# A perceiver layer with routed experts: GpSimd's warming gather moved ahead of the normalised rows

**Trace summary.** One profiled execution on the slowest core, in us unless ns is written; L12 is line 12 of the kernel. 1 busy time (PEld: TensorE's weight loads), 2 busy tenths in 40 slices (PEclk: granted clock), 3 DMA queues, 4 the chain that ended last, 5 costly groups with the idle time before them and its releaser, 6 DMA issues.

```text
span 626.9 us, 10864 instructions
## 1 busy us (share of the span) xinstructions
PE 604.3 (96%) x4049; PEld 517.7 (83%) x4049; DVE 459.5 (73%) x812; ACT 336.0 (54%) x604; POOL 266.0 (42%) x321
## 2 busy tenths in 40 slices
PE   8999999899999999998999998999999999999995
PEld 7889988898889988996676776888888888888884
DVE  4877688866977698768898966876867667676851
ACT  4547523673257423562867672665564747565550
POOL 4317920684147531695454533134242433324222
PEclk9999999999999999999999989999999999999999
DMA  8988887899869836872000494899999999999642
GB/s 288 334 302 229 274 314 198 226 278 298 301 178 291 236 86 188 226 208 68 2 2 2 159 396 160 315 322 346 330 331 357 316 356 328 355 328 357 237 151 84
DMA packets 66147, 152.89 MB, mean 244 GB/s; under 512 B 7648, under 2 KB 47968, under 8 KB 55200
## 3 DMA queue, kind: packets, MB, share of 16 engines
q1 hardware_dynamic: 61728, 146.04, 69.8%
q0 software_dynamic: 4368, 6.16, 5.0%
HBM read 121.91 MB, written 31.59 MB: 245 GB/s over the span
## 4 chain that ended last, share of the span: by engine, by line
PE 76%; DVE 9%; POOL 6%; ACT 3%; issue 3%; DMA 2%; POOLq 0%; DVEq 0%; ACTq 0%
PE psum L1719 19%; PE psum L1326 14%; PE psum L1451 13%; PE psum L1736 12%; PE psum L1491 9%; POOL wide_low L610 4%; PE psum L1401 2%; DVE head_max L990 2%; DVE region_a L995 1%; POOL wide_high L608 1%; PE psum L1367 1%; PE psum L1331 1%; PE psum L1594 1%; PE psum L1534 1%; DMA region_w<-sums_by_token,tokens 1%
## 5 line engine op out<-in xcount | busy, mean ns | idle before, releaser
L704 ACT ACTIVATE wide_high<-region_a 128x1024 fp32r<-128x1024 f32 (+1 forms) x108 | 107.7, 998 | 95.4 <-PE psum L1719 95.4
L1156 DVE TENSOR_TENSOR wide_low<-region_a,wide_high 128x1024 fp32r<-128x1024 f32 x92 | 112.2, 1222 | 57.9 <-ACT wide_high L704 57.9
L610 POOL TENSOR_TENSOR wide_low<-region_a,wide_high 128x512 fp32r<-128x512 f32 x64 | 82.4, 1289 | 18.3 <-ACT wide_high L704 14.2
L1736 PE MATMUL psum<-region_a,region_w 128*128 128x256 f32 x368 | 83.3, 379 | 0.0
L1491 PE MATMUL psum<-turned_high,wide_low 128*128 128x256 f32 x256 | 79.7, 311 | 2.4 <-DVE turned_low L1067 1.6
L1719 PE MATMUL psum<-wide_low,turned_high 128*128 128x512 f32 x184 | 77.9, 424 | 0.2 <-DVE turned_high L1258 0.2
L1736 PEld LDWEIGHTS psum<-region_a,region_w 128*128 128x128 f32 x368 | 69.7, 190 | 10.2
L1719 PE MATMUL psum<-wide_high,turned_low 128*128 128x512 f32 x184 | 72.4, 393 | 0.0
L1491 PE MATMUL psum<-turned_high,wide_high 128*128 128x256 f32 x256 | 72.2, 282 | 0.0
L1491 PE MATMUL psum<-turned_low,wide_high 128*128 128x256 f32 x256 | 72.2, 282 | 0.0
L1719 PE MATMUL psum<-wide_high,turned_high 128*128 128x512 f32 x184 | 72.1, 392 | 0.0
(11 more groups left out here) (230 smaller groups left out, 1241.9 us busy)
## 6 DMA issues: line engine op xcount, KB each, us to landing
region_a<-turned_up SPq DMA_DIRECT2D x23, 2048.0 KB, 10.1
region_a<-turned_down SPq DMA_DIRECT2D x23, 1024.0 KB, 7.5
region_a<-ctx_dram SPq DMA_DIRECT2D x16, 1024.0 KB, 9.1
turned_up<-region_w SPq DMA_DIRECT2D x64, 256.0 KB, 4.0
region_w<-L_ffn_wg_dram SPq DMA_DIRECT2D x16, 512.0 KB, 6.1
region_w<-L_ffn_wu_dram SPq DMA_DIRECT2D x16, 512.0 KB, 6.2
region_w<-L_ffn_wd_dram SPq DMA_DIRECT2D x16, 512.0 KB, 5.8
turned_down<-region_w SPq DMA_DIRECT2D x32, 256.0 KB, 3.9
```

The source lines that it names most:

```text
L610: nc.gpsimd.tensor_tensor(val_lo[:, g % 4], ctx_sb[n][:, g * PAIR:(g + 1) * PAIR, :], val_hi[:, g % 4].bitcast(F32), ALU.subtract).then_in ...
L704: return nc.scalar.activation(dst, src, ACT.Copy)
L1156: nc.vector.tensor_tensor(w_lo[:, k % RING], group_of(k), w_hi[:, k % RING].bitcast(F32), ALU.subtract).then_inc(low_ready, 1)
L1736: last = nc.tensor.matmul(to[:, 0:D], hidT[n][:, ic * P:(ic + 1) * P], rows, start=ic == 0, stop=ic == IC - 1)
```

**Old kernel.**

| what | value |
|---|---|
| median of 3 runs | 628.83 us |
| profiled execution, its own time | 628.76 us |
| its span | 626.9 us |
| mean granted clock of TensorE | 0.993 |
| PE busy | 604.3 us (96%) |
| DVE busy | 459.5 us (73%) |
| ACT busy | 336.0 us (54%) |
| POOL busy | 266.0 us (42%) |
| chain that ended last | PE 76%, DVE 9%, POOL 6%, ACT 3%, issue 3%, DMA 2% |

**Computes.**

```python
x = x + xattn(layernorm(x), ctx)          # scores, softmax over 4096 keys, w2 on [x, output]
x = x + local_attn(layernorm(x))          # windows of 64, 16 heads of 16
x_flat = layernorm(x).reshape(-1, 256)    # 1024 tokens
logits = x_flat @ gate_w.T
top_v, top_i = top_k(logits, 2)
probs = softmax(top_v)
for e in range(8):
    hidden = silu(x_flat @ wg[e].T) * (x_flat @ wu[e].T)       # 1024 inner columns
    acc = acc + combine[e][:, None] * (hidden @ wd[e].T)
x = x + acc
```

**Patch.** The warming gather moves ahead of GpSimd's normalised rows. It now reads the turned weights in DRAM, seen as rows of 256 (it takes rows 1024 to 1151 of them), and waits for all weight stores in place of the stores of rows and zeros. It still writes the tile `xg[3]`. The waits for the stored rows and zeros now stand behind it, ahead of the first real gather. GpSimd's multiplication of `behind` by `rstd` no longer has the wait for stored rows ahead of it.

```diff
+            for n in range(2):
+                pool.wait_ge(w_stored[n], 16 * QUADS * E * NMAT // 2 + FIRST)
+            pool.indirect_dma_start(out=xg[AHEAD - 1], out_offset=None, in_=up_dram.rearrange("e d (a n) -> (e d a) n", n=D),
+                                    in_offset=bass.IndirectOffsetOnAxis(ap=spare_i[:, 0:1], axis=0)).then_inc(spare_gathered, 16)
             for s in range(2):
                 pool.wait_ge(rstd3_ready, s + 1)
                 for t in range(*LAST_ROWS[s]):
...
-            pool.wait_ge(rows_stored, 16 * DUOS)
-            pool.wait_ge(zero_stored, 32)
-            pool.wait_ge(w_turned, E * NMAT * STEPS)
-            pool.indirect_dma_start(out=xg[AHEAD - 1], out_offset=None, in_=x3_dram,
-                                    in_offset=bass.IndirectOffsetOnAxis(ap=spare_i[:, 0:1], axis=0)).then_inc(spare_gathered, 16)
             pool.wait_ge(rstd3_ready, len(LAST_ROWS))
             pool.wait_ge(behind_ready, 1)
             nc.gpsimd.tensor_tensor(behind[:, :], behind[:, :], rstd[:, :], ALU.mult).then_inc(behind_scaled, 1)
             pool.wait_ge(spare_gathered, 16)
+            pool.wait_ge(zero_stored, 32)
+            pool.wait_ge(rows_stored, 16 * DUOS)
             pool.wait_ge(tokens_ready, 1)
             for j in range(AHEAD):
                 gather_rows(j)
```

**Outcome.** Change in run time: -0.46%.

| | before | changed |
|---|---|---|
| median | 629.94 us (13 runs, 628.46 to 631.97) | 627.24 us (13 runs, 626.30 to 630.14) |
| ratio to before | | 0.9954, 95% interval 0.9939 to 0.9969 |
| profiled execution | 628.76 us, span 626.9 | 627.06 us, span 625.2 |
| mean granted clock of TensorE | 0.993 | 0.991 |

The kernel became 0.46% faster by the ratio, which is 2.9 us of 629.94 (interval 2.0 to 3.8); the two medians differ by 2.70 us. The busy totals hardly move (PE 604.3 and 604.4 us), so what was won is waiting.

The account below looks back on a forecast made before the run. The prediction took the start of the expert stage, held by the warming gather, as the bound: the real gather starts 2.2 us earlier, VectorE's low parts leave 1.95, so 628.83 - 1.95 = 626.9 us, range 625.8 to 629.2.

Parts of the forecast that it names:

- The warming gather, not the token list, sets the start.: Start of expert stage: tokens ready at 381.09 us, but the warming gather releases GpSimd's first real gather at 383.38.
- The stored rows are there about 4 us ahead of the tokens, so their wait costs nothing in its new place.: GpSimd ahead of the first real gather: stored rows ready by 377.11 us, so waiting for them there adds nothing.
- The warming gather fits GpSimd's gap of 1.41 us.: GpSimd ahead of the normalised rows: the gather needs 1.25 us of idle time; rows slip a few tenths at most.
- The gather's start, 381.2 us, and landing, 384.3.: First real gather on GpSimd: starts at about 381.2 us, 2.2 us earlier, and lands at about 384.3.
- VectorE's own work on the low parts: VectorE ahead of splitting turned rows: two low parts keep it busy until 385.04 us, leaving 1.95 of 2.2 us.
- 628.83 - 1.95 = 626.9 us.: Whole kernel: TensorE is the chain behind the split, nearly without gaps, so the 1.95 us shift reaches the end.
- The strongest way to no gain: First real gather: warming wears off or was not order; takes about 5.9 us, kernel about 629.4; no separate chance given.

**Why the prediction was right, and where a term was mis-sized.**

The main cause of the measured gain: GpSimd's first real gather of expert rows waited for a warming gather to land, not for the token list. With only that wait postponed, and nothing moved, the kernel took 626.81 us against 630.65 for the kernel before beside it (ratio 0.9948); with the whole change it took 627.24 against 629.94 (ratio 0.9954).

- **"The warming gather, not the token list, sets the start."** Right. In the changed kernel the first real gather is released by the token list. From the end of the token list to VectorE's first split of turned rows it took 5.93 us before and 4.11 after. Changing only what the warming gather reads, with the waits ahead of the first real gather kept, left 6.02 us and a time of 629.63 us beside 630.27 for the kernel before.
- **"The stored rows are there about 4 us ahead of the tokens, so their wait costs nothing in its new place."** Right. With the waits for stored rows put back ahead of the gate's multiplication, the kernel took 626.82 us (ratio 0.9947), and the tokens still released the first real gather.
- **"The warming gather fits GpSimd's gap of 1.41 us."** Right: the rows behind it slipped by 0.08 us. The place was not even needed; with the gather behind those rows the kernel took 626.75 us (ratio 0.9955).
- **The gather's start, 381.2 us, and landing, 384.3.** Both came later than forecast: GpSimd began at 381.93, 0.8 us after the tokens, because between the release and the gather's first record stand 0.72 us of issue that the sum left out. The gather landed at 384.72, TensorE's turns took from 384.76 to 385.21, and VectorE's split began at 385.24. VectorE's own work on the low parts, forecast as the last thing ahead of the split, ended at 385.13: the turned rows came last, by 0.1 us. So 1.78 us came instead of 1.95, in this pair of profiles. (With only the wait postponed the gather started 0.28 us after the tokens, and there VectorE was last, as forecast.)
- **"628.83 - 1.95 = 626.9 us."** The time came out at 627.24. The gain, 2.7 us by the medians and 2.9 by the ratio (interval 2.0 to 3.8), was larger than 1.95. The step that was off in size is the last one, which counts the wait alone and starts from 628.83 us, the median of 3 executions, of which the profiled one took 628.76. That the time is met within 0.4 us is partly luck: the start was 1.1 us below the later median of 629.94, and the gain was forecast 0.8 us too small, and the two cancel in good part. The usual execution of the kernel before is slower: 31 of its 63 timed ones were above 630 us. A second profile of it, at 630.97 us, had the same wait (5.98 us from the token list to the first split) but showed TensorE at half clock from 388.5 to 391.9 us, behind 2.14 us of idle time ahead of the first turn, at a price of 1.6 us. All 25 executions above 630 us whose clock is on record have a mean granted clock of 0.991 or less, and 23 of the other 25 have 0.992 or more. In the changed kernel that idle time is 0.22 us, and 1 of 13 executions is far above the rest. So, by these profiles, the change removes 1.8 us of waiting, and 1.6 us more in executions where the clock falls. That the second term fills the gap to 2.9 us is likely, not shown: with more matmuls in the idle time of the kernel before, executions above 630 us became fewer (2 of 11, beside 6 of 17), but the median, 629.39 against 629.54, did not move measurably.
- **The strongest way to no gain: without the warming the real gather takes about 5.9 us, as the warming one did.** Wrong in its price. (The warming gather landed after 6.0 us; 4.65 + 1.25 leaves out GpSimd's multiplication of 0.33 us between the two terms.) Without any warming gather the first real one landed 3.04 us after its start, and the kernel took 627.45 us. The 6 us of the warming gather go with full DMA engines: it was issued while the third expert's weights were loading, and eight real gathers issued under such loads later in the same execution took 8.5 us in the median. The warming is worth 0.36 us in the traces.

**What to carry to other kernels.**

A preparation that another instruction waits for is itself a step on the path: look at what its own start waited for, and wait for its landing only where its result or its buffer is used. The duration of a DMA in a trace belongs to the moment in which it was issued (3 us or 6 to 8 us for the same gather here), so do not price the same DMA elsewhere by it without looking at what the DMA engines carried then. And when a change closes an idle gap of TensorE, read the granted clock behind that gap in more than one execution, since a single profile may be of an execution in which it did not fall.

**What the runs showed of the hardware.**

- A gather of 128 rows of 1 KB landed in 2.7 to 3.3 us when it was the first real one, issued into nearly idle DMA engines (share 0.23 or less), and in 5.9 to 7.7 us as the warming one, issued into full ones (share about 1.0). With the same place and waits it took 6.0 us from the stored rows and 5.9 us from the turned weights.
- The same idle time of TensorE (2.10 and 2.14 us) was followed by full clock in one execution and by 3.4 us at half clock in another of the same kernel.
- The start of the first real gather stood 0.28 us after the token list where the warming gather had been issued 3.8 us before the first real one, and 0.8 to 0.9 us in the changed kernel and in those with the warming gather farther away or absent. What sets this half microsecond was not isolated.
